# Perceiver-style block on eight cores: token projections from split fp16/bf16 halves or from unsplit fp32

**Profiler page.** How to read it: one execution, slowest core, us unless ns; L and a number is a source line. 1 busy time by engine, 2 the same in 40 slices (tenths; PEclk the granted TensorE clock), 3 DMA queues, 4 the chain that set the end, 5 groups by cost and what they waited for, 6 DMA issues and landing times.

```text
span 456.6 us, 18291 instructions; the slowest of 8 cores (449.8 to 456.6 us)
## 1 busy us (share of the span) xinstructions
PE 342.6 (75%) x8067; PEld 200.3 (44%) x8067; DVE 337.1 (74%) x851; ACT 300.7 (66%) x556; POOL 215.6 (47%) x201
## 2 busy tenths in 40 slices
PE   0320389698877888879979758787878788978986
PEld 0220359444444444534954324443434433344554
DVE  5999995678999899887045538887787864847675
ACT  2146171359999999993233659999999996024641
POOL 2074130437888666530022647888888863101410
PEclk9999989999999999999997879988989898999989
DMA  6200304710000000001439950000000000005030
GB/s 120 94 1 2 97 1 68 191 48 4 4 4 5 3 4 4 4 4 17 79 87 321 329 191 4 4 4 1 4 4 3 4 26 2 0 1 181 4 93 6
DMA packets 15439, 23.13 MB, mean 51 GB/s; under 512 B 4128, under 2 KB 7680, under 8 KB 15360
## 3 DMA queue, kind: packets, MB, share of 16 engines
q1 hardware_dynamic: 13552, 20.60, 15.9%
q10 hardware_dynamic: 1808, 1.36, 1.5%
HBM read 19.78 MB, written 0.08 MB: 43 GB/s over the span
## 4 chain that ended last, share of the span: by engine, by line
ACT 28%; PE 26%; DVE 23%; issue 17%; SPq 3%; POOL 2%; DMA 1%; ACTq 0%; DVEq 0%; POOLq 0%
ACT work L776 9%; ACT work L726 5%; PE weighed_ps L983 3%; PE conv_ps L972 3%; SPq L452 3%; ACT scores_ps L733 3%; ACT work L788 3%; PE conv_ps L1080 2%; PE conv_ps L1073 2%; DVE w_qkv L1418 2%; PE scores_ps L1020 2%; ACT w_qkv L704 2%; DVE w_qkv L1416 2%; ACT work L740 2%; PE turned_ps L1032 2%
## 5 line engine op out<-in xcount | busy, mean ns | idle before, releaser
L540 POOL TENSOR_TENSOR work<-work 128x480 f16<-128x480 f32 (+1 forms) x88 | 88.1, 1023 | 61.2 <-DVE work L1557 33.9
L776 ACT ACTIVATE work<-weighed_ps 64x480 f32<-64x480 f32 (+1 forms) x176 | 97.3, 553 | 6.8 <-PE weighed_ps L1057 5.7
L556 POOL TENSOR_TENSOR work<-work 128x512 f16<-128x512 f32 (+1 forms) x44 | 50.5, 1148 | 67.8 <-ACT work L740 67.8
L1073 PE MATMUL conv_ps<-work,w_nb 128*128 128x480 f32 (+1 forms) x88 | 48.1, 630 | 33.5 <-ACT work L788 33.5
L726 ACT ACTIVATE work<-turned_ps 128x1024 f16<-128x1024 f16 (+1 forms) x44 | 44.2, 1004 | 19.5 <-PE turned_ps L1032 18.6
L1618 DVE TENSOR_REDUCE mx<-scores_ps 128x16 f32<-128x480 f32 (+1 forms) x44 | 28.2, 640 | 37.8 <-PE scores_ps L1020 37.6
L1080 PE MATMUL conv_ps<-work,w_nb 128*128 128x480 f32 (+1 forms) x88 | 49.8, 650 | 0.0
L518 POOL TENSOR_TENSOR w_qkv<-w_qkv 128x512 bf16<-128x512 f32 x28 | 33.6, 1204 | 21.1 <-ACT w_qkv L704 19.9
L1020 PE MATMUL scores_ps<-work 64*32 64x30 f16 x2816 | 35.0, 175 | 7.6 <-issue 7.5
L1057 PEld LDWEIGHTS weighed_ps<-work 30*128 30x128 f16 x2752 | 26.6, 96 | 29.9 <-issue 29.7
L1020 PEld LDWEIGHTS scores_ps<-work 64*32 64x32 f16 x2816 | 24.6, 91 | 33.1 <-issue 28.7
(11 more groups left out here) (279 smaller groups left out, 683.4 us busy)
## 6 DMA issues: line engine op xcount, KB each, us to landing
w_qkv<-w_q SPq DMA_DIRECT2D x2, 2048.0 KB, 20.2
marks_area<-w_o SPq DMA_DIRECT2D x2, 2048.0 KB, 23.8
work<-key_scratch SPq DMA_DIRECT2D x4, 512.0 KB, 4.5
work<-feats SPq DMA_DIRECT2D x32, 64.0 KB, 2.5
w_up_area<-w_a SPq DMA_DIRECT2D x1, 2048.0 KB, 12.1
w_qkv<-w_a SPq DMA_DIRECT2D x1, 2048.0 KB, 10.6
w_qkv<-w_k SPq DMA_DIRECT2D x1, 1024.0 KB, 9.0
w_qkv<-w_v SPq DMA_DIRECT2D x1, 1024.0 KB, 11.8
```

The lines of the kernel that those rows point to most:

```text
L540: ins = pool.tensor_tensor(over(G["d"][:, slot, g, 32 * first:], [[32, n // GROUP], [K, GROUP], [1, K]]), over(G["sorted_t"][:, b, g, cols ...
L556: pool.tensor_tensor(G["a_lo"][:, 1 - par, blocks], G["et"][:, 1 - par, blocks], G["a_hi"][:, 1 - par, blocks], ALU.subtract).then_inc(wei ...
L776: ins = act.activation(over(G["u"][rows, par, q, :], [[ROWS, STRIPS], [ROWS * STRIPS, tiles(t)], [1, ROWS]]), over(weighed_ps[rows, 0, c0: ...
L1073: pe.matmul(to, w_nb[:, L, 0, :], G["u"][:, par, 0, 0:n * K], start=True, stop=False)
```

**Old kernel.**

- median of 3 runs: 458.85 us (458.44 to 459.05)
- the profiled execution, its slowest core: 456.6 us
- spans of the eight cores: 449.8 to 456.6 us
- TensorE busy: 342.6 us (75%)
- VectorE busy: 337.1 us (74%)
- ScalarE busy: 300.7 us (66%)
- GpSimd busy: 215.6 us (47%)

**Computes.**

```python
# x (2, 64, 1024), points (2, 1024, 3) from ctx_4096
x = x + xattn(points, layernorm(x), ...)      # graph part, two layers of windows of 10 points
x = x + attn(layernorm(x), Wq, Wk, Wv, Wo)
x = x + ffn(layernorm(x), A, B, Wr)

def attn(x, Wq, Wk, Wv, Wo):                  # 32 heads, 8 key/value heads, head size 32
    q, k, v = x @ Wq, x @ Wk, x @ Wv          # 64 tokens x 1024; Wq 1024x1024, Wk and Wv 1024x256
    q, k = rope(q), rope(k)
    return softmax(causal(q k^T / sqrt(32))) v @ Wo       # Wo 1024x1024

def ffn(x, A, B, Wr):                         # 64 experts of rank 16, 16 chosen for each token
    gates = softmax(top16(x @ Wr.T))
    h = einsum('nd,krd->nkr', x, A)           # 1024 x 1024
    return 2.0 * einsum('nkr,kdr->nd', h * gates, B)

# graph part, per layer: for every point and each of 4 sort orders, 10 neighbours;
# small attention over the 10, a linear map, a 1x1 convolution, instance norm, leaky ReLU, max over the 10
```

**Patch.** Weights and tokens stay fp32. `project` makes 8 fp32 products instead of 24 of 16 bits: even chunks in column tile 0, odd chunks in column tile 1. The splitting of the weights (`low_half`, `high_half_for_pool`, `high_half_for_dve`, with their semaphores and schedule) and that of the tokens (`turned_high`, `turned_low`) are gone, and so is the scale of 16. TensorE waits for the DMA of the weights instead of their halves.

```diff
-            def project(b, halves, first, order=range(KC)):
-
-                high_x, low_x = ([T["x16"][:, k, C * part:C * (part + 1)] for k in range(KC)] for part in range(2))
-                todo = [[], []]
+            def project(b, area, first, order=range(KC)):
+
                 for k in range(KC):
-                    todo[0].append((high_x[k], halves[:, first + order[k], 0, :]))
-                    todo[1].append((low_x[k], halves[:, first + order[k], 0, :]))
-                    todo[k % 2].append((high_x[k], halves[:, first + order[k], 1, :].bitcast(BF16)))
-                for n in range(len(todo[0])):
-                    for tile in range(2):
-                        ins = pe.matmul(bank[b][C * tile:C * (tile + 1), :], *todo[tile][n], start=(n == 0),
-                                        stop=(n == len(todo[0]) - 1), tile_position=(0, C * tile), skip_group_check=True)
+                    tile = k % 2
+                    ins = pe.matmul(bank[b][C * tile:C * (tile + 1), :], T["xt"][:, k, :], area[:, first + order[k], :],
+                                    start=(k < 2), stop=(k >= KC - 2), tile_position=(0, C * tile), skip_group_check=True)
                 return ins
...
@@ scalar, the loops' step
                     if t < ALL_STEPS:
                         turned_out(t)
-                    for c in pool_chunks(L, t):
-                        high_half_for_pool(c)
-                    for c in dve_chunks(L, t):
-                        high_half_for_dve(c)
                     if t < ALL_STEPS:
                         exponentials(t)
...
@@ scalar, the token part
-            turned_high(0)
+            turned(0, T["xt"])
...
-            turned_high(1)
-            for c in range(UP_CHUNKS // 2):
-                high_half_for_dve(KC + c)
-                high_half_for_pool(LOOP_CHUNKS + c)
+            turned(1, T["xt"])
...
@@ gpsimd, the loops' step
                         differences(t + 1, 1 - par, b)
-                    for c in pool_chunks(L, t):
-                        low_half(c)
...
@@ tensor, the token part
-                pe.wait_ge(low_by_pool, qkv_done[n])
-                project(4 + n, qkv_halves, KC * n).then_inc(qkv_projected, 1)
+                pe.wait_ge(qkv_weights_loaded[n], 16 * 2 if part == 2 else 16)
+                project(4 + n, w_qkv, KC * n).then_inc(qkv_projected, 1)
...
-            pe.wait_ge(turned_low_ready, 4)
-            pe.wait_ge(low_by_dve, KC)
-            pe.wait_ge(low_by_pool, LOOP_CHUNKS)
+            pe.wait_ge(turned_tokens_moved, 4)
+            pe.wait_ge(out_weights_loaded, 16 * 2)
...
-            project(5, up_halves, 0).then_inc(up_projected, 1)
-            pe.wait_ge(low_by_dve, len(split_by_dve))
-            pe.wait_ge(low_by_pool, len(split_by_pool))
-            project(6, qkv_halves, 0).then_inc(up_projected, 1)
+            pe.wait_ge(up_weights_loaded, 16)
+            project(5, w_up_area, 0).then_inc(up_projected, 1)
+            pe.wait_ge(up_weights2_loaded, 16)
+            project(6, w_qkv, UP_CHUNKS).then_inc(up_projected, 1)
...
@@ vector, the token part
-            turned_low(1, 2)
-            for c in range(KC, len(split_by_dve)):
-                low_half(c)
```

More of the change, by code:

```diff
@@ L49 @@
 CHUNK = 512
-X_SCALE = 16.0
 PERMS = ((2, 0, 3, 1), (1, 3, 0, 2))
@@ L166, in program @@
         feats2 = sb("feats2", [P, B, N], F32)
-        marks_area = sb("marks_area", [P, OUT_CHUNKS + 2, CHUNK], F32)
+        marks_area = sb("marks_area", [P, OUT_CHUNKS, CHUNK], F32)
         kcol = sb("kcol", [P, B * METHODS * NB], F32)
@@ L189, in program @@
         w3b = sb("w3b", [P, C], F32)
-        w_qkv = sb("w_qkv", [P, QKV_CHUNKS + 1, CHUNK], F32)
-        w_up_area = sb("w_up_area", [P, UP_CHUNKS + 1, CHUNK], F32)
+        w_qkv = sb("w_qkv", [P, QKV_CHUNKS, CHUNK], F32)
+        w_up_area = sb("w_up_area", [P, UP_CHUNKS, CHUNK], F32)
         w_route = sb("w_route", [P, KC, EXPERTS], F32)
@@ L224, in program @@
                       ("a_lo", (2, TILES * HEADS, 32), F16), ("h", (COLS,), F32)]
-        plan_token = [("x1", (N,), F32), ("wide", (4 * N,), F32), ("sc", (4, 4, C), F32), ("xt", (KC, C), F32), ("x16", (KC, 2 * C), F16),
+        plan_token = [("x1", (N,), F32), ("wide", (4 * N,), F32), ("sc", (4, 4, C), F32), ("xt", (KC, C), F32),
                       ("qkv", (QKV,), F32), ("qt", (KC, C), F32), ("kt", (KC, C), F32), ("ctx", (CHUNK,), F32),
@@ L241, in flat @@
             return area[:].rearrange("p s n -> p (s n)")
-        def halves_of(area):
-            return flat(area).bitcast(F16).rearrange("p (s h n) -> p s h n", h=2, n=CHUNK)
         marks = flat(marks_area)[:, 0:NB * N].bitcast(F16).rearrange("p (a b c) -> p a b c", a=2, b=NB)
[L247 to L272, removed]
         C_, _ = views(flat(w_qkv),
@@ L323, in program @@
         qkv_weights_loaded = [sem(f"qkv_weights_loaded{n}") for n in range(len(QKV_ORDER))]
-        high_for_pool, low_by_pool, high_for_dve, low_by_dve = (sem(n) for n in ("high_for_pool", "low_by_pool", "high_for_dve", "low_by_dve"))
-        low_rows_moved, turned_low_ready = (sem(n) for n in ("low_rows_moved", "turned_low_ready"))
+        low_rows_moved = sem("low_rows_moved")
         tokens_loaded = sem("tokens_loaded")
@@ L334, in program @@
         up_projected, hidden_ready, down_projected, down_moved_down, result_ready = (sem(n) for n in ("up_projected", "hidden_ready", "down_projected", "down_moved_down", "result_ready"))
-        router_input_moved = sem("router_input_moved")
         third_offset, third_scaled, third_leaky, third_added = (sem(n) for n in ("third_offset", "third_scaled", "third_leaky", "third_added"))
@@ L351, in steps @@
                 step(t, t % 2, None)
[L353 to L362, removed]
         def turned_bank(L, b):
@@ L456, in _ @@
                     sp.wait_ge(later_summed, JOBS)
-                    sp.dma_start(w_up_area[:, 1:, :], w_a[:, 0:CHUNK].rearrange("(k p) n -> p k n", p=P)).then_inc(up_weights_loaded, 16)
+                    sp.dma_start(w_up_area[:], w_a[:, 0:CHUNK].rearrange("(k p) n -> p k n", p=P)).then_inc(up_weights_loaded, 16)
                     sp.dma_start(w_route[:], w_r.rearrange("(k p) n -> p k n", p=P)).then_inc(router_loaded, 16)
@@ L462, in _ @@
                     for n, part in enumerate(QKV_ORDER):
-                        raw = w_qkv[:, KC * n + 1:KC * (n + 1) + 1, :]
+                        raw = w_qkv[:, KC * n:KC * (n + 1), :]
                         if part < 2:
@@ L472, in _ @@
             for half in range(2):
-                first = (KC + 1) * half + 1
+                first = KC * half
                 sp.dma_start(marks_area[:, first:first + KC, :],
@@ L512, in _ @@
                 ins.then_inc(later_compared_by_pool, 1)
[L514 to L518, removed]
             for L in range(2):
@@ L570, in _ @@
                                    ALU.subtract).then_inc(attention_shifted, 1)
-            for c in range(LOOP_CHUNKS, len(split_by_pool)):
-                low_half(c)
         @block.scalar
@@ L686, in sorted_out @@
                     act.activation(G["sorted_t"][:, b, g, HALF_WINDOW:HALF_WINDOW + 512], bank[4 + 2 * g][:, :], ACT.Copy).then_inc(sorted_moved, 1)
[L689 to L714, removed]
             for L in range(2):
@@ L826, in turned @@
                                    ACT.Copy).then_inc(turned_tokens_moved, 1)
[L829 to L833, removed]
             def low_out(b, at):
-                act.activation(low_part[0:C, at:at + CHUNK], bank[b][C:P, :], ACT.Copy, scale=1.0 / X_SCALE).then_inc(low_rows_moved, 1)
+                act.activation(low_part[0:C, at:at + CHUNK], bank[b][C:P, :], ACT.Copy).then_inc(low_rows_moved, 1)
             def deviation(n):
@@ L886, in _ @@
             deviation(1)
[L887 to L892, removed]
+            turned(2, T["xt"])
             act.wait_ge(logits_ready, 2)
@@ L1175, in _ @@
             dense(bank[7], WARM_UP_TOKENS[8])
-            pe.wait_ge(turned_low_ready, 2)
+            pe.wait_ge(turned_tokens_moved, 2)
             def heads_turned(src, first, to):
@@ L1252, in _ @@
             dense(bank[7], WARM_UP_TOKENS[5])
-            pe.wait_ge(turned_low_ready, 4)
-            pe.wait_ge(low_by_dve, KC)
-            pe.wait_ge(low_by_pool, LOOP_CHUNKS)
+            pe.wait_ge(turned_tokens_moved, 4)
+            pe.wait_ge(out_weights_loaded, 16 * 2)
             for half in range(2):
-                project(2 + half, out_halves, (KC + 1) * half, CONTEXT_ORDER).then_inc(out_projected, 1)
+                project(2 + half, marks_area, KC * half, CONTEXT_ORDER).then_inc(out_projected, 1)
             dense(bank[7], WARM_UP_TOKENS[6])
@@ L1261, in _ @@
             dense(bank[7], WARM_UP_TOKENS[7])
-            pe.wait_ge(router_input_moved, 2)
+            pe.wait_ge(turned_tokens_moved, 6)
             pe.wait_ge(router_loaded, 16)
@@ L1267, in _ @@
             ins.then_inc(routed, 1)
```

(34 more changed lines are left out.)

**Effect.** Run time went down by 4.1%.

The kernel after takes 440.74 us (median of 4 runs, 438.79 to 445.55) against 458.95 us (median of 4, 458.44 to 460.11) before. The ratio is 0.9587, with a 95% interval of 0.9557 to 0.9617: 4.1% faster. One run of the kernel after, the one of 445.55 us, was a slow one (granted clock 0.91 to 0.95 on one die against 0.97 to 0.98 on the other), and every ratio here compares fast runs alone. The profiled execution took 441.58 us, its slowest core 439.7 us; the eight cores' spans lie between 432.5 and 439.7 us.

What follows compares the result with a forecast made beforehand. The prediction took ScalarE to set the pace in both graph loops. From 458.85 us, less 23 for copies, plus 3 for the token part and 2 for steps held up by TensorE, it gave 441 us, range 436 to 447.

Steps and rivals of the forecast that it cites:

- The price of a copy: Both graph loops: each weight copy costs 0.52 us of span wherever ScalarE has no gap.
- How many of them counted: Both graph loops: of 48 copies removed, three in early steps and one in the drain don't count; 44 x 0.52, about 23 us.
- Steps held up by TensorE: Second loop: granted clock near 0.9 leaves TensorE little slack at 4.85 us a step; 2 us allowed.
- The fp32 projection: Token part: four rounds of 0.89 us in overlapping column tiles, about 3.6 us, 0.9 more per projection.
- this case: Counter-case: fp32 products in two tiles don't overlap, projection 7.1 us, seven add about 26, ending near 462 us; slower 0.05.
- The token part on the path: Token part: longer projections, less the output projections' earlier end, together +3 us.
- The +0.9 forecast for keys and values: Token part: the longer fp32 projection of keys and values adds 0.9 us on the path.
- the +0.9 for the second query half: Token part: the longer fp32 projection of the second query half adds 0.9 us on the path.
- The output projections: Token part: start some 4 us earlier without the split before them, each longer, ending only 1 us sooner.
- The router, up and down projections: End of token part: about 2.3 us added at the two up projections, which VectorE now waits for.
- The gain term: Both graph loops: 44 ScalarE copies of 0.52 us off the path, about 23 us gained.
- the two cost terms: Token part longer by 3 us, and 2 us allowed for second-loop steps that TensorE holds up.

**Why the prediction was right.**

**The cause.** The two graph loops are paced by ScalarE, and the change takes 48 copies of 128x512 (weight chunks rounded to fp16) off it. That is the gain: with those copies alone put back into the faster kernel the time was 459.53 us, against 440.74 us without them and 458.95 us before the change. With the 48 subtractions on GpSimd and VectorE put back instead, it was 438.61 us, no slower. A step in the late second loop was 5.89 us with two copies and is 4.86 us with none; these 13 steps took 76.6 us and now take 63.5 us on the mean of the cores.

**The price of a copy: right.** The prediction took 0.52 us for a copy from the difference of two steps, not the 0.62 us for which one instruction is busy. With the copies put back alone ScalarE's timeline shows both: a copy runs 0.62 us and the next instruction starts 0.52 us after it. The Trainium skill, page "ScalarE: Activation LUTs", section "What ACT_TABLE_LOAD costs", puts such an instruction at 186 ns + 0.833 ns per element of a row, with back-to-back ones overlapping by about 93 ns; an estimate by it for 512 elements is 186 + 427 - 93 = 520 ns, and the trace agrees with its 0.52 us.

**How many of them counted: somewhat too many.** It was forecast that 44 of the 48 lie on the path, 23 us. Measured in the two profiled executions are 3.0 us in the first loop, 2.3 in the early and 13.1 in the late steps of the second, and 1.6 in the drain behind it: 20.0 us. In the profiled executions of three variants with the same loops, which differ only in the token part, it is 21.3 to 21.8 us. The late steps (26 copies, 13.5 us) and the early ones (4 of 7 counted, 2.1 us) gave what was forecast. Two stretches gave less. In the first loop 8 copies were counted at 4.2 us and gave 3.0, or 3.6 to 3.8 in the three variants: seven of the eight steps became about 0.5 us shorter, but the third of them still takes 5.4 us, since ScalarE now waits there for VectorE (0.53 us on core 0). In the last step and the drain there were 7 copies, 6 of them counted at 3.1 us, and they gave 1.6. On core 6 before, the last three (at 380.02, 384.35 and 386.58 us) stand among idle times of ScalarE of 0.59 to 1.23 us, which can take them in.

**Steps held up by TensorE: 2 us were allowed, at most 0.3 came.** The 13 late steps take 63.5 us, and 13 times ScalarE's 4.86 is 63.2. TensorE's granted clock in the late steps was 0.90 to 0.94 on the eight cores before (1.00 is the level of 2.4 GHz, 0.50 that of 1.2 GHz), and the prediction feared a TensorE at that clock in steps of 4.85 us. After the change the same stretch reads 1.00 on all eight cores. On core 6 TensorE was idle for 10.6 of 53 us before and for 5.2 of 44 us after. With the copies alone put back the clock read 0.90 to 0.94 again. The Trainium skill, page "TensorE: Matmul & The Clock Gate", section "What's actually happening", says that the default state is throttled and that activity releases it; the trace agrees, with 1.00 where TensorE idles less. The step that failed is the assumption that the clock of a stretch stays as it was when its pace changes.

**The fp32 projection: right.** A projection of 8 fp32 products was forecast at 3.6 us, four rounds of two products side by side, and took 3.61 us; the 24 products of 16 bits took 2.73. It rests on the two column tiles working at the same time. With all products in a single tile a projection took 6.9 us and the kernel 461.63 us, later than before the change. The prediction had put this case at 462 us, with 23 us gained and 26 us lost; the run gained 21.8 us in the loops and the drain and lost 24.9 us behind them, so this hit too has two errors that cancel. The Trainium skill, page "TensorEngine Tiling (Array Packing)", section "Key Properties", says that different tiles can execute weight loads and matmuls in parallel; the trace agrees for fp32 products, with 3.61 us in two tiles against 6.9 in one.

**The token part on the path: forecast +3 us, measured +1.6.** From the last loop step to the end it took 87.0 us before and after. Of that the drain went from 31.2 to 29.6 us, which is counted with the copies above. The other three pieces follow, as means over the cores.

Keys, queries and attention, from the first turn of the normed tokens to the turn of the attention's result, went from 26.48 to 28.24 us. The +0.9 forecast for keys and values and the +0.9 for the second query half came true.

The output projections, up to the turn of the second normed tokens, went from 12.78 to 12.46 us: 0.3 given back where 1 was forecast. The reason given for it was wrong. The prediction had TensorE's output projections start some 4 us earlier and end 1 us sooner, because the splitting of the last 8 chunks stood before them. Counted from the start of this piece they began at 1.70 us before the change and at 1.45 after, and ended at 7.07 and at 8.54 us, so 1.5 us later and not sooner. They had not waited for that splitting. It had held up VectorE, which reads their results: its first addition began at 7.01 us and now begins at 5.15. Core 6 before shows the projections, the last subtractions and the first addition:

```profile
428.93 5.37 PE L1169 MATMUL weighed_ps<-marks_area,work 128*64 128x512 f16 x48 [0.18 <-DVE work L1753]
429.95 4.37 DVE L1546 TENSOR_TENSOR w_qkv<-w_qkv 128x512 bf16<-128x512 f32 x3 [0.34 <-ACT w_qkv L714]
434.24 0.67 DVE L1830 SCALAR_TENSOR_TENSOR work<-weighed_ps,work 64x512 f32<-64x512 f32 x1
```

After the change no subtraction stands between them:

```profile
412.23 7.09 PE L1062 MATMUL weighed_ps<-marks_area,work 128*64 128x512 f32 x32
415.93 0.68 DVE L1695 TENSOR_TENSOR work<-weighed_ps,work 64x512 f32<-64x512 f32 x1 [5.21 <-PE weighed_ps L1062]
```

Of the 1.9 us that VectorE starts earlier, all but 0.3 went into the second projection, which ends later, and into fillers. These are products whose results nothing reads; they keep TensorE going while it would wait. The 18 behind the projections now end some 0.4 us after the normed tokens are ready. With 9 of them the piece took 12.09 us.

The router, up and down projections, from there to the end, went from 16.56 to 16.71 us. This is the term that was most mis-sized, forecast at +2.3 and measured at +0.15. Before the change TensorE stood idle for 1.71 us ahead of it on every core, and the router and the first up projection then ran at a falling clock on seven of eight cores. On core 6 before (the columns are the span, the busy time of TensorE, its weight loads, VectorE, ScalarE and GpSimd, the granted clock, DMA's share and GB/s):

```profile
440.00:442.00 2.00, 1.85 (x15) 1.35 (x16) 0.76 (x3) 1.41 (x5) 0.00 (x0) 0.83 0.22 78
442.00:444.00 2.00, 2.00 (x18) 1.73 (x18) 0.86 (x5) 1.19 (x1) 0.00 (x0) 0.50 0.00 0
444.00:446.00 2.00, 2.00 (x18) 1.52 (x16) 1.76 (x11) 0.35 (x1) 0.00 (x0) 0.81 0.00 0
```

After it there is no gap, and the same work runs at 1.00 on all cores:

```profile
423.30:425.00 1.70, 1.52 (x19) 1.16 (x19) 0.00 (x0) 1.25 (x3) 0.00 (x0) 1.00 0.64 220
425.00:427.00 2.00, 2.00 (x19) 1.16 (x18) 1.17 (x8) 1.04 (x2) 0.00 (x0) 1.00 0.04 8
427.00:429.00 2.00, 2.00 (x12) 1.00 (x10) 1.76 (x8) 0.00 (x0) 0.00 (x0) 1.00 0.00 0
```

The one core that kept its clock there before the change (core 2) took 15.78 us for this piece, against 16.51 us after on the same core: with the clock at 1.00 in both, the fp32 products cost 0.7 us there. VectorE's gating work keeps it from the first up projection's result until some 5 us after the router, and TensorE works meanwhile. The other cores got back what fp32 cost by the clock. Why the clock falls behind a gap on some cores and not on others stays open; two cores of the kernel after lost it later, at the down projections, and took 17.4 and 17.2 us.

**The sum.** Forecast were -23 +3 +2 = -18 us, measured -18.2 us between the medians. The gain term was 3 us too large by the two profiled executions, 1 to 2 us by the variants with the same loops, and the two cost terms, 5 us together, came to less than 2. These errors cancel. That the loops would pay for the change was reasoned; that the time came out at 441 us to the microsecond is partly luck.

**What to carry to other kernels.**

A small helper job on the engine that sets the pace costs its full start-to-start time (0.52 us here) in each step without a gap, while the same number of jobs on engines with slack costs nothing until their step is full. So when a cheaper product is bought by preparing its operands, set the preparation's cost on the pacing engine (20 us) against what the product saves on its own path (1.6 us). And put products for 64 tokens in both column tiles: here that decides between 440.74 and 461.63 us.

**What the runs showed of the hardware.**

- The granted clock depends on the pace that another engine sets: 0.90 to 0.94 in late steps of 5.89 us, 1.00 in steps of 4.86 us, 0.90 to 0.94 again with ScalarE's copies back.
- TensorE runs ahead across column tiles. With the products of a projection written as eight records for tile 0 and then eight for tile 1, a second stream of records started 1.8 us after the first one, beside its fifth record, and the projection took 5.37 us, where a single tile takes 6.9.
- After the same gap of TensorE, 1.50 us, the clock fell on three cores and not on five; after one of 1.71 us, in the kernel before, on seven and not on one.
